# Feed-forward: the quantisation's last product for the second half of the columns on GpSimd, with a hand-over to TensorE's turns

**Profiler page.** The page is one execution under the profiler, slowest core; times in us unless marked ns, Lnnn a source line. Parts: engine busy times, 40 slices in busy tenths (PEclk is TensorE's granted clock), DMA queues, the critical chain, the costliest instruction groups (busy, mean ns, idle before and its releaser), DMA issues.

```text
span 3195.4 us, 37530 instructions
## 1 busy us (share of the span) xinstructions
PE 2786.8 (87%) x12768; PEld 1624.2 (51%) x12768; DVE 2357.2 (74%) x4807; ACT 1364.2 (43%) x2547; POOL 704.9 (22%) x489
## 2 busy tenths in 40 slices
PE   3668899998899998899996899990579999999998
PEld 2555654455664454764454764340246556566564
DVE  6996788997788997687996783019866676766766
ACT  2744237745337755327752326545621321412314
POOL 2561013341013342003342001001000230400304
PEclk9988899999899999899998899995769999999999
DMA  5010000101000001000003000103010000000000
GB/s 166 1 48 1 1 1 17 24 14 51 1 1 16 22 18 51 1 1 14 24 18 64 2 1 14 27 15 109 10 21 1 1 14 1 14 1 1 14 1 14
DMA packets 57131, 65.11 MB, mean 20 GB/s; under 512 B 27414, under 2 KB 46347, under 8 KB 56305
## 3 DMA queue, kind: packets, MB, share of 16 engines
q1 hardware_dynamic: 56945, 62.75, 7.2%
HBM read 44.53 MB, written 9.19 MB: 17 GB/s over the span
## 4 chain that ended last, share of the span: by engine, by line
PE 61%; DVE 25%; ACT 6%; issue 3%; POOL 2%; DMA 2%; SPq 0%; DVEq 0%; ACTq 0%; POOLq 0%
PE psum L1917 14%; PE psum L414 9%; PE psum L1088 4%; PE psum L1221 3%; PE psum L936 3%; PE psum L1977 3%; DVE arena L580 3%; PE psum L1106 3%; PE psum L914 3%; PE psum L404 2%; PE psum L405 2%; DVE arena L738 2%; PE psum L927 2%; PE psum L1241 2%; DVE arena L575 1%
## 5 line engine op out<-in xcount | busy, mean ns | idle before, releaser
L1917 PE MATMUL psum<-weights,arena 128*128 128x384 f16 x3072 | 535.0, 329 | 5.0 <-DVE arena L2273 4.0
L414 PE MATMUL psum<-arena,weights 128*128 128x512 f32 (+1 forms) x1024 | 524.4, 594 | 5.4 <-ACT arena L492 5.4
L492 ACT ACTIVATE arena<-psum,minus_scale 128x512 f32<-128x512 f32 x512 | 350.3, 685 | 218.4 <-PE psum L414 216.6
L2276 DVE SCALAR_TENSOR_TENSOR arena<-psum,arena 128x384 f32<-128x384 f32 x480 | 296.0, 617 | 193.8 <-PE psum L1917 183.4
L1917 PEld LDWEIGHTS psum<-weights,arena 128*128 128x128 f16 x3072 | 304.3, 99 | 194.3 <-issue 9.1
L635 POOL TENSOR_TENSOR arena<-arena 128x1024 f32<-128x1024 f32 x96 | 206.0, 2146 | 367.4 <-DVE arena L580 367.0
L257 POOL TENSOR_SCALAR shifted<-mean_var 128x4 f32<-128x4 f32 x40 | 9.7, 243 | 1240.7 <-DVE mean_var L234 1240.7
L2152 POOL TENSOR_TENSOR arena<-arena 128x512 f32<-128x512 f32 x112 | 147.6, 1321 | 509.8 <-ACT arena L2091 499.5
L580 DVE TENSOR_TENSOR_SCAN arena<-weights,arena 128x1026 f32<-128x1026 f32 x96 | 220.4, 2296 | 14.0 <-ACT weights L485 2.8
L414 PEld LDWEIGHTS psum<-arena,weights 128*128 128x128 f32 (+1 forms) x1024 | 166.3, 163 | 99.6 <-ACT arena L492 12.6
L404 PE MATMUL psum<-arena 128*128 128x512 f16 x512 | 194.3, 379 | 4.2 <-DMA arena<-arena 4.2
(11 more groups left out here) (345 smaller groups left out, 5183.8 us busy)
## 6 DMA issues: line engine op xcount, KB each, us to landing
arena<-arena SPq DMA_DIRECT2D x64, 128.0 KB, 2.3
arena<-head_inv SPq DMA_DIRECT2D x32, 256.0 KB, 3.4
weights<-in_qkv SPq DMA_DIRECT2D x2, 3072.0 KB, 15.5
weights<-gate_upT_kept SPq DMA_DIRECT2D x4, 1408.0 KB, 6.0
x_all<-in_x SPq DMA_DIRECT2D x4, 1024.0 KB, 12.0
weights<-in_cWkv SPq DMA_DIRECT2D x4, 1024.0 KB, 10.3
out<-x_all SPq DMA_DIRECT2D x4, 1024.0 KB, 4.4
weights<-downT_kept SPq DMA_DIRECT2D x4, 640.0 KB, 7.0
```

Source lines behind the costliest of these rows:

```text
L414: pe.matmul(psum[0:rows, 3 + turn % 2, :], value_and_ones(kt, hd), expd[:, i % 2, :], start=kt == 0, stop=kt == NT - 1).then_inc(pv2_done, 1)
L492: a.activation(expd[:, i % 2, :], psum[:, i % 3, :], ACT.Exp, bias=minus_scale[:, :], scale=SCALE / QK ** 2).then_inc(exp_done, 1)
L1917: last = pe.matmul(psum[:, n % PROJ_BANKS, 0:W3], zT_parts[:, of_z, c, k * P:(k + 1) * P], w_parts[:, c, e, of_w, :], start=c == 0 and j == 0,
L2276: step_ = v.scalar_tensor_tensor(qkv[:, k, :], src, router_w[:, k, e:e + 1], qkv[:, k, :], ALU.mult, ALU.add)
```

**Starting point.**

- time, median of 3 runs (lowest to highest): 3202.74 us (3195.11 to 3202.98)
- time of the profiled execution: 3197.14 us
- its span: 3195.4 us
- TensorE matmuls busy: 2786.8 us, 87%
- VectorE busy: 2357.2 us, 74%
- ScalarE busy: 1364.2 us, 43%
- GpSimd busy: 704.9 us, 22%
- granted TensorE clock, mean: 0.94 of full speed

**Computes.**

```python
def fp4_quant_dequant(x):
    shape = x.shape
    xb = x.reshape(shape[:-1] + (shape[-1] // BLOCK, BLOCK))      # BLOCK = 16
    scale = jnp.max(jnp.abs(xb), axis=-1, keepdims=True) / 6.0
    scale = jnp.maximum(scale, jnp.float32(1e-12))
    xn = xb / scale
    idx = jnp.searchsorted(_MID, jnp.abs(xn))
    q = _GRID[idx] * jnp.sign(xn) * scale                         # the last product
    return q.reshape(shape)

def fp4_linear(x, w):
    return jnp.einsum('bsk,nk->bsn', fp4_quant_dequant(x), fp4_quant_dequant(w))

def _L0_ffn_ref(x, w_gate, w_up, w_down):
    ...
    h = jax.nn.silu(fp4_linear(x, w_gate)) * fp4_linear(x, w_up)
    return fp4_linear(h, w_down)
...
x = x + _L0_ffn_ref(_layernorm(x, axis=-1), L0_ffn_w_gate, L0_ffn_w_up, L0_ffn_w_down)
```

**Change tried.** For every tile of the feed-forward the last multiplication of the second piece (columns 352 to 703) is executed by GpSimd. VectorE's step before it raises `h_steps`; GpSimd waits for that, multiplies, and raises `h_rest`. TensorE's turn waits for VectorE's first piece and for `h_rest`; before the scratch is written again, VectorE waits for `h_rest` of the tile before. The two small norm steps keep their place in GpSimd's order relative to the data: the first half after the sixth tile, the second after the eighth. The two semaphores are existing ones (`ctx_copied`, `turned_kept`), the second counted on from 12.

```diff
--- before.py
+++ after.py
@@ -248,8 +248,8 @@
                 for k in tiles:
                     aggregate(v, own, k, n, to)
 
-        def norm_pool(g, n, to=by_stage):
-            for half in range(2):
+        def norm_pool(g, n, to=by_stage, halves=range(2)):
+            for half in halves:
                 tiles = slice(half * NT // 2, (half + 1) * NT // 2)
                 g.wait_ge(to.stats_ready, 2 * n + half + 1)
                 if half == 1:
@@ -1077,7 +1077,20 @@
         h_amax, h_inv = r.take(2, FQ // QB), r.take(2, FQ // QB)
         assert r.at <= zq.at - 2 * NT * (D + D // QB)
 
-        def ffn_pe(pe, own, j):
+        h_steps, h_rest, REST_BEFORE = ctx_copied, turned_kept, 12
+
+        def ffn_pool(g, b, n):
+            for k in range(NT):
+                g.wait_ge(h_steps, k + 1)
+                at = slice(FQ, 2 * FQ)
+                g.tensor_tensor(hid[:, k % 2, at].rearrange("p (n q) -> p n q", q=QB),
+                                h_scaled[:, at].rearrange("p (n q) -> p n q", q=QB),
+                                h_amax[:, 1].unsqueeze(2).to_broadcast([P, FQ // QB, QB]), ALU.mult).then_inc(h_rest, 1)
+                if k == 5:
+                    norm_pool(g, n, halves=(0,))
+            norm_pool(g, n, halves=(1,))
+
+        def ffn_pe(pe, own, b, j):
 
             def gate_up(k):
                 if k >= 1:
@@ -1090,7 +1103,8 @@
                 last.then_inc(gu_psum, 1)
 
             def turn(k):
-                pe.wait_ge(h_ready, 2 * (k + 1))
+                pe.wait_ge(h_ready, k + 1)
+                pe.wait_ge(h_rest, REST_BEFORE + NT * b + k + 1)
                 if k >= 1:
                     pe.wait_ge(hT_ready, 3 * k)
                 for i, (at, wide) in enumerate(FK):
@@ -1175,9 +1189,12 @@
                 own.bring(v.tensor_tensor(hid[:, q, :].rearrange("p (a x) -> p a x", a=2),
                                           silu_gate[:, q, :].rearrange("p (a x) -> p a x", a=2),
                                           psum[:, 2:4, 0:FQ], ALU.mult), hid_made, k + 1)
+                if k >= 1:
+                    v.wait_ge(h_rest, REST_BEFORE + NT * b + k)
                 quantize(v, own, [(hid[:, q, i * FQ:(i + 1) * FQ], h_scaled[:, i * FQ:(i + 1) * FQ],
                                    h_power[:, i * FQ:(i + 1) * FQ], h_amax[:, i], h_inv[:, i]) for i in range(2)],
-                         lambda piece, last: own.bring(last, h_ready, 2 * k + piece + 1))
+                         lambda piece, last: own.bring(last, h_ready, k + 1),
+                         handed=lambda ins: own.bring(ins, h_steps, k + 1))
 
             def add(k):
                 v.wait_ge(down_psum, k + 1)
@@ -2381,7 +2398,7 @@
         ROUND = 1.5 * 2.0 ** 22
         BELOW = 1.0 - 2.0 ** -23
 
-        def quantize(v, own, pieces, finished, rows=P):
+        def quantize(v, own, pieces, finished, rows=P, handed=None):
 
 
             def blocks(a):
@@ -2410,9 +2427,14 @@
                 for i, piece in enumerate(pieces):
                     if before[i] is not None:
                         v.wait_ge(*before[i])
-                    own(step(*piece))
+                    if handed is not None and step is steps[-1] and i == len(pieces) - 1:
+                        handed(step(*piece))
+                    else:
+                        own(step(*piece))
                     before[i] = own.last
             for i, (x, scaled, power, amax, inv) in enumerate(pieces):
+                if handed is not None and i == len(pieces) - 1:
+                    break
                 v.wait_ge(*before[i])
                 finished(i, v.tensor_tensor(blocks(x), blocks(scaled), each(amax), ALU.mult))
 
@@ -2707,7 +2729,7 @@
                 if scan:
                     pe.wait_ge(split_ready, 1)
                 cross_pe(pe, own, b, j)
-                ffn_pe(pe, own, j + 1)
+                ffn_pe(pe, own, b, j + 1)
                 cosine_pe(pe, own, j + 2)
                 loop_pe(pe, True, scan)
                 cosine_out_pe(pe, (0, 1, 2))
@@ -2784,7 +2806,7 @@
                     skew_clear_pool(g)
                 cross_pool(g, b, n + 1, NT * (j + 1))
                 norm_pool(g, n + 1)
-                norm_pool(g, n + 2)
+                ffn_pool(g, b, n + 2)
                 cosine_pool(g)
                 loop_pool(g, True, scan)
                 if scan:
```

**Effect.** The edit hardly moved the run time (+0.31%).

| | before | after |
|---|---|---|
| median of 20 executions (lowest to highest), us | 3198.06 (3195.03 to 3206.35) | 3207.30 (3201.36 to 3217.02) |
| ratio, 95% interval | | 1.0031 (1.0022 to 1.0040) |
| span of the profiled execution, us | 3195.4 | 3214.5 |

The change makes the kernel slower by about 9 us. Executions of one kernel differ by 11 to 16 us (table); the profiled one is a little under the median before and near the high end after, so the two spans differ by twice what the medians do.

A forecast was written before the change was run, and what follows sets the result against it. The prediction took TensorE to bound the feed-forward, with VectorE's saved time off the path. Later turns of 0.3 to 0.6 us a batch summed to +1 to +2.5 us over four, giving 3204 us, between 3196 and 3213.

The forecast's parts named there:

- TensorE sets the pace: Feed-forward: from the third tile on TensorE's turns start without any wait; only the second tile's waits for the last product, 1.18 us.
- VectorE's saved time is worth nothing: Feed-forward, 32 tiles: one of two products of about 0.52 us leaves VectorE, off the path, becoming longer silu waits.
- GpSimd's product takes 1.05 us: Per tile: about 0.5 us fixed plus 1.6 ns a column for 352 columns; ready 0.3 us later than now.
- The second tile's turn is 0.3 us later: Feed-forward, second tile: its turn takes all of the 0.3 us by which GpSimd's product is later.
- later turns under 0.1 us each: Feed-forward, turns after the second tile's: with 0.25 us of slack they lose under 0.1 us each.
- The sum of +1 to +2.5 us: Whole kernel, four batches: 0.3 to 0.6 us a batch from late turns, less than 0.1% in all.
- The chance of 0.82: Whole kernel: chance of a time within 0.3%, beside 0.04 for faster and 0.14 for slower.
- The way to slower that was named: GpSimd's product takes about 2 us beside working VectorE; turns ready 1.2 us later, 4 us a batch, 3219 us; slower 0.14.

**Why the prediction's range held and its sum missed most of the loss.**

**The main cause.** The changed kernel is slower by 9 us (3207.30 for 3198.06, ratio 1.0031, 1.0022 to 1.0040). In its trace 2.7 us are direct delay in the feed-forward, because TensorE's turn of a tile now waits for GpSimd's product. The larger part is TensorE's clock: the 0.6 us of delay a batch moves an unchanged wait of 1.92 us, at the start of the following cosine stage, to where the granted clock falls to half behind it for 6.8 us. In the profiled executions that cost 3.0, 3.0 and 2.9 us in batches 1 to 3; the kernel before had the same wait and kept the full clock. Two runs carry this. With TensorE given unread transposes in that wait and the next one, the changed kernel took 3196.15 us, 0.9993 (0.9984 to 1.0002) of the kernel before. With no GpSimd product at all, only one unneeded VectorE product that made the second tile's turn 0.56 us late, the kernel before took 3207.92 us.

**It is not only the profiled execution.** The mean granted clock is on record for every execution: 0.9372 on average over the 20 of the changed kernel and 0.9374 over the 12 with the one unneeded product, against 0.9401 over 35 of the kernel before. Three stretches of 6.8 us at half the clock are 0.0032 of the span, so the loss is the rule. The one execution of the changed kernel with a full 0.942 was its fastest, 3201.36 us.

**What the position is.** In the clock records of each trace every rise and fall of the granted clock lies on one evenly spaced series of instants, to 0.002 us. In the eight cases where the wait of 1.92 us was followed by the lower clock (three in the changed kernel, three with the one unneeded product, two with GpSimd on the first piece), TensorE had run out of work 0.15 to 0.42 us behind the latest of these instants. In the sixteen where the clock stayed full, it was 1.05 us or more behind it; the fourth batch of each of the six traces that have this wait is among these, at 1.54 us or more. Counted on the series, the changed kernel and the kernel before with its waits filled come to the second tile's turn of the first three feed-forwards at the same place, to 0.02 us. At the wait TensorE's work ends 0.17 to 0.29 us before an instant of the series in the latter and 0.29 to 0.42 us behind it in the changed kernel: the 0.6 us of the feed-forward carry it across.

**TensorE sets the pace, VectorE's saved time is worth nothing: right.** VectorE's 12.7 us less of work shortened nothing; its next hidden product waits for the silu, and these waits grew from 13.9 to 21.7 us in all.

**GpSimd's product takes 1.05 us, an estimate from its products of 1024 and 512 columns: right.** It took 1.00 us.

**The second tile's turn is 0.3 us later, later turns under 0.1 us each, 0.3 to 0.6 us a batch: right in size.** The turn's wait went from 1.18 to 1.50 us. Of the later turns most lost nothing and two 0.15 us each, and the feed-forward of the second batch lost 0.58 us. Over four batches it was 2.7 us, just above the 2.5 forecast, because the last batch lost 0.9.

**The sum of +1 to +2.5 us: the failed step.** It took the stages behind the feed-forward to run as before, only later. The direct delay was there, but a shift of half a microsecond was not neutral behind it: a term of some 7 to 9 us was missing, the clock lost at the next stage's first wait. The chance of 0.82 for no change beyond 0.3% rested on the missing term; the measured ratio, 1.0031, lies on that bound, with an interval to both sides of it.

**The number was near by luck.** The forecast of 3204 us started from a median of three executions, 3202.74 us, and added 1 to 2; over twenty executions the kernel before takes 3198.06. The start was 4.7 us too high, which hid over half of the missing term. The range up to 3213 us, 10 us above its start, held the time, but the way to slower that the prediction gave was another one.

**The way to slower that was named, a product of 2 us on GpSimd beside a working VectorE: it did not come.** GpSimd's product kept its 1.00 us in all 32 cases; the 2 us had no row behind them. The contention that exists goes the other way: with GpSimd on the first piece, VectorE's product began while GpSimd's ran and took 0.99 us instead of 0.52. In the change as made VectorE starts 0.17 us earlier, and neither product is longer.

**Is it delay as such?** No. With TensorE busy for 2.40 us more in each feed-forward, 9.6 us in all, the kernel took 3204.66 us, 6.7 more than the kernel before, and the clock stayed full at the start of the cosine stage. The position of the wait decides, not the size of the shift.

The Trainium skill, "TensorE: Matmul & The Clock Gate", section "What's actually happening", says that the default state of the clock is the throttled one, that activity releases it, and that what the chip watches runs freely and is not reset when a kernel starts. These traces agree on the last point: the series of instants on which the clock changes, carried back to the kernel's first instruction, has its first instant anywhere from 0.12 to 2.84 us after it in the eight traces. An identical wait of 1.92 us was followed by a clock of 1.00 in one kernel and 0.52 in the other.

**What stays open.** No wait of 1.92 us began between 0.42 and 1.05 us behind an instant of the series, so where exactly the loss ends is not known. Why the fourth batch comes to its wait at another position than the first three was not tried. The changed kernel with filled waits came out 1.8 us below the kernel before with filled waits, though its feed-forwards still lose their 0.6 us; its mean granted clock is higher (0.942 for 0.940), but where it gains is not known. The kernel before keeps its spread with TensorE busy in these waits (3194.87 to 3206.62 us), so that spread comes from another place, which was not looked for.

**What to carry to other kernels.**

Where TensorE is the pace and the clock is granted by its activity, a wait of two microseconds ahead of a dense stretch is a risk even when it costs nothing now: a shift of half a microsecond before it brought the clock down behind it here. Before a change of timing is put down as neutral, look up the next waits of TensorE in the timeline and the granted clock behind them; here unread transposes in two waits, 1.69 and 0.71 us of them, took the loss away, and they gained nothing where no clock was lost. Taking work from an engine that already waits for TensorE buys nothing, and handing it to a slower engine puts that engine's latency into TensorE's turn.

**What the runs showed of the hardware.**

- A delay of 0.56 us a batch cost 7 to 10 us, one of 2.40 us cost 6.7: the time is not a steady function of a delay, because the clock of 2.4 GHz falls to 1.2 behind an idle time of 1.92 us at some positions (0.15 to 0.42 us behind an instant of the series on which this trace's clock changes) and not at others (1.05 us and more).
- With unread fp32 transposes of the identity in the two waits (1.69 and 0.71 us) the granted clock was 1.00 in all three batches. In the trace of the changed kernel with them, one first wait, the second batch's, was at a losing position (0.22 us behind an instant); only there does the trace itself show that they hold the clock.
- VectorE's product of two SBUF operands took 0.99 us instead of 0.52 when it began 0.39 us after GpSimd's of 1.00 us; GpSimd's did not lengthen. VectorE's products with a PSUM operand kept their 0.89 us beside GpSimd's. The Trainium skill, "SBUF — State Buffer", section "Who interferes with whom", says that a VectorE instruction with two SBUF inputs and a GpSimd instruction that reads SBUF contend for a shared port, that the port pair is an exclusive lock, and that the order of issue decides who blocks. The trace agrees on who contends; on the blocking nearly so: VectorE's product ended 0.38 us after GpSimd's, less than the 0.52 us it needs alone, and GpSimd's, begun 0.17 us after VectorE's in the change as made, took the same 1.00 us as when it was first.
